# Half of an expert network's tiles run before the last batch is routed, with fills spread over three batches and a new order of the steps

### What does this kernel compute?

```python
xn = _layernorm(x, axis=-1)
x = x + _L0_attn_ref(xn, ...) + _L0_ffn_ref(xn, ...)
...
def _moe(x, router_w, router_b, w1, w2, w3):          # 4096 tokens, 8 experts, top 2
    logits = xf @ router_w + router_b
    vals, idx = jax.lax.top_k(logits, TOPK)
    scores = jax.nn.softmax(vals, axis=-1)
    oh = jax.nn.one_hot(idx, E, dtype=jnp.float32)
    pos = jnp.cumsum(jnp.cumsum(oh, axis=0), axis=1).astype(jnp.int32)
    emask = oh * (pos < cap)                            # cap = 512
    tmask = jnp.sum(emask, axis=-1)
    assign = jnp.einsum('tke,e->tk', emask, jnp.arange(E, dtype=jnp.float32)).astype(jnp.int32)
    m = jnp.max(assign, axis=-1)                        # one expert per token
    def ff(w1e, w2e, w3e):
        h = jax.nn.gelu(xf @ w2e * (xf @ w1e), approximate=False)
        return h @ w3e
    ...
    y = y_all[m, jnp.arange(n)]
    slot = jnp.where(tmask[..., None] > 0, y[:, None, :], xf[:, None, :])
    out = jnp.einsum('tkD,tk->tD', slot, scores)
h = x + _attention(_rmsnorm(x, g1), wq, wk, wv, wo)     # 16 heads of 64, causal, 512 tokens
return h + _moe(_rmsnorm(h, g2), router_w, router_b, w1, w2, w3)
```

### What was edited?

The experts run in two passes. After batch 6 is routed, the first 20 tiles (`EARLY = 5` rounds) are named from counts in which only blocks that are surely full are taken; they are loaded when batch 6's scatter has landed. Round 0 stands ahead of the step HG of the last batch, round 1 ahead of PC, and rounds 2, 3 and 4 with the two steps that drain them ahead of SC. The other 19 tiles (39 in all, not 40) are named after the last batch's R2 and run behind the last body as a second pipeline. Three moves of work between engines apply to every batch: the scaling of h1 goes from DVE to ACT (H1R) and POOL (HG), the running sums of G3 and P3 go from DVE to POOL, and P2 takes fewer DVE operations. The fills of `sorted_rows` go from 15 of 774 KB in the first batch to 45 of at most two blocks over three batches. The down weights are loaded by ACT's queue, the second factor uses three banks in place of four, and nearly every side step gets another place. Cut to its core:

```diff
-NS = -(-(B * NT + E - 1) // SG) * SG
-NG = NS // SG
+NS = B * NT + E - 1
+NG = -(-NS // SG)
+EARLY = 5
+NE = EARLY * SG
...
-NFILL, FILL = 15, 6
+FILLS = [(r + a, 2) for a in range(0, MOST, 2) for r in REGION]
+FILLS = FILLS[:2 * HQ] + [(REGION[0] + a, 2) for a in range(MOST, B * NT, 2)] + [(SPARE, 1)]
...
-    put(3, 3, ("EE", 0, 1), ("H1R", -1, 0))
+    put(2, 7, ("H1R", -1, 0), ("KH", 0, 1), ("Q", 0, 5))
+    put(3, 3, ("HG", -1, 0))
...
-    put(15, 5, ("SC", -1, 0))
+    put(15, 2, ("SC", -1, 0))
...
+        def rounds(which, kind):
+            if which != B:
+                return ()
+            return {"H1S": (-1,), "HG": (0,), "PC": (1,), "SC": (2, 3, 4, 5, 6)}.get(kind, ())
...
# SyncE
+            sp.wait_ge(s_expert, 1)
+            for i in range(EARLY):
+                at_ = fetch(i)
+                if i == 0:
+                    sp.wait_ge(s_scat, 16 * (B - 1) * NT)
...
+                load(i, at_)
+            sp.wait_ge(s_expert, 2)
+            for i in range(EARLY, NG):
+                at_ = fetch(i)
+                if i == EARLY:
+                    sp.wait_ge(s_scat, 16 * B * NT)
+                load(i, at_)
...
# GpSimd
-                    if kind == "D" and which == 0 and 1 <= i <= NFILL:
-                        pool.dma_start(blocks[(i - 1) * FILL:i * FILL].rearrange("t p w -> p t w"),
-                                       empty_row[:, :].unsqueeze(1).to_broadcast([P, FILL, W])).then_inc(s_zero, 16)
+                    if kind == "D" and (b + rel) * HQ + i < len(FILLS):
+                        first, n = FILLS[(b + rel) * HQ + i]
+                        pool.dma_start(blocks[first:first + n].rearrange("t p w -> p t w"),
+                                       empty_row[:, :].unsqueeze(1).to_broadcast([P, n, W])).then_inc(s_zero[b + rel], 16)
...
+                    if kind == "G3":
+                        pool.wait_ge(s_top, at("top", "G2", rel, 0))
...
+                        nc.gpsimd.tensor_tensor(tk[:, 0, :, 0], mx[:, 1, :], mx[:, 0, :], ALU.subtract).then_inc(s_dif, 1)
+                        nc.gpsimd.tensor_copy(ohc[:, 0], carry[:, :, :])
+                        link(nc.gpsimd.tensor_tensor(ohc[:, 1], carry[:, :, :], oh[:, 0], ALU.add))
+                        for n in range(2, NT):
+                            link(nc.gpsimd.tensor_tensor(ohc[:, n], ohc[:, n - 1], oh[:, n - 1], ALU.add))
+                        nc.gpsimd.tensor_tensor(carry[:, :, :], ohc[:, NT - 1], oh[:, NT - 1], ALU.add).then_inc(s_oh, 1)
...
+                    if kind == "HG":
+                        pool.wait_ge(s_scaled, at("scaled", "H1R", rel, 0))
+                        nc.gpsimd.tensor_tensor(xf, xf, row("g2").unsqueeze(1).to_broadcast([P, NT, D]), ALU.mult).then_inc(s_xf, 1)
...
# TensorE
+            def expert_round(i, first, end):
+                for pair in range(2):
+                    if first <= i < end:
+                        for k in range(2 * pair, min(2 * pair + 2, size(i))):
+                            factor(i, k)
+                    if first < i <= end:
+                        turn_hidden(i - 1, pair)
+                if i + 1 < end:
+                    turn_tokens(i + 1)
+                if first <= i - 2 < end:
+                    outputs(i - 2)
...
                 for kind, rel, i in order.steps[which]:
+                    for early in rounds(which, kind):
+                        if early < 0:
+                            turn_tokens(0)
+                        else:
+                            expert_round(early, 0, EARLY)
...
+            turn_tokens(EARLY)
+            for i in range(EARLY, NG + 2):
+                expert_round(i, EARLY, NG)
...
# ScalarE
+                    for early in rounds(which, kind):
+                        if early < 0:
+                            act.wait_ge(s_wo, HQ // 2 * B - 1)
+                            act.dma_start(wdown[:, :, :, :], w_down.rearrange("e (c p) n -> p e c n", p=P)).then_inc(s_wdown, 16)
+                            tokens(0)
+                        elif early < EARLY:
+                            expert_round(early, EARLY)
...
+                    elif kind == "H1R":
+                        if b + rel > 0:
+                            act.wait_ge(s_scat, 16 * NT * (b + rel))
+                        act.wait_ge(s_rstd, at("rstd", "H1S", rel, 0))
+                        for n in range(NT):
+                            last = nc.scalar.activation(xf[:, n, :], h1[:, n, :], ACT.Copy, scale=st[:, 7, n:n + 1])
+                        last.then_inc(s_scaled, 1)
...
# VectorE, at the end of R2
+                        if which >= B - 1:
+                            name_tiles(link, which - (B - 1))
+                            own = (s_expert, which - (B - 1) + 1)
```

More of the change, by code:

```diff
@@ new lines, in body_steps @@
+    put(6, 2, ("LG", -1, 0), ("LK", 0, 4), ("QH", 0, 6))
+    put(6, 6, ("Q", 0, 7))
+    put(6, 7, ("QL", 0, 6))
+    put(7, 0, ("XH", 1, 0))
+    put(7, 2, ("RR", 0, 3))
+    put(7, 3, ("G2", -1, 0))
+    put(7, 4, ("LO", 0, 1))
+    put(7, 5, ("QR", 0, 7))
+    put(7, 7, ("XL", 1, 0))
+    put(8, 0, ("XN", 1, 0), ("LK", 0, 5))
+    put(8, 2, ("ZO", 0, 0), ("WO", 0, 2))
+    put(8, 4, ("G3", -1, 0), ("QH", 0, 7), ("Q", 1, 0))
+    put(8, 5, ("LS", 0, 2))
+    put(8, 6, ("QL", 0, 7))
+    put(9, 2, ("LS", 0, 3), ("RR", 0, 4))
@@ L448, in attention_kernel @@
         s_chain = sem("s_chain")
+        s_route = sem("s_route")
+        s_chosen = sem("s_chosen")
         s_half = sem("s_half")
         s_setup = sem("s_setup")
-        s_act_end = sem("s_act_end")
-        s_zero = sem("s_zero")
-        s_tot = sem("s_tot")
+        s_wdown = sem("s_wdown")
+        s_zero = [sem(f"s_zero{q}") for q in range(-(-len(FILLS) // HQ))]
         s_expert = sem("s_expert")
@@ L705, in body @@
                 pool_own[0] = own
+            pool.wait_ge(s_setup, 1)
             run_bodies(pool, body)
             for i in range(NG):
-                for k in range(SG):
+                for k in range(size(i)):
                     pool.wait_ge(s_ys, i * SG + k + 1)
@@ L725, in split_product, with turn_tokens, factor @@
                 return nc.tensor.matmul(out_, ll, rh, start=False, stop=True)
+            expert_of = {}
+            def turn_tokens(i):
+                pe.wait_ge(s_xs[i], 16 * size(i))
+                if i > 0:
+                    pe.wait_ge(s_xstc, i)
+                for k in range(size(i)):
+                    last = nc.tensor.transpose(tile(bank[0], k), xs(i * SG + k)[:, 0:D], const("ident"))
+                last.then_inc(s_xst, 1)
+            def factor(i, k):
+                j = i * SG + k
+                if k == 0:
+                    if i in (0, EARLY):
+                        pe.wait_ge(s_expert, 1 if i == 0 else 2)
+                    if i == 0:
+                        pe.wait_ge(s_wexp, 16)
+                    for q in range(size(i)):
+                        expert_of[i, q] = pe.value_load(expert[0:1, i * SG + q:i * SG + q + 1], min_val=0, max_val=E - 1)
+                    pe.wait_ge(s_xstc, i + 1)
+                if j >= 3:
+                    pe.wait_ge(s_ehp, j - 2)
+                nc.tensor.matmul(bank[1 + j % 3][:, :], xsT[i % 2][:, k, :],
+                                 wup[:, bass.ds(expert_of[i, k], 1), :].rearrange("p e n -> p (e n)"),
+                                 start=True, stop=True).then_inc(s_eup, 1)
@@ new lines, in turn_hidden @@
+            def turn_hidden(i, pair):
+                if i * 2 + pair > 0:
+                    pe.wait_ge(s_ehtc, i * 2 + pair)
+                for k in range(2 * pair, min(2 * pair + 2, size(i))):
+                    pe.wait_ge(s_ehg, i * SG + k + 1)
+                    for c in range(2):
+                        last = nc.tensor.transpose(bank[4][:, (k % 2) * HID + c * P:(k % 2) * HID + (c + 1) * P],
+                                                   ehg[i % 2][:, k, c * P:(c + 1) * P], const("ident"))
+                last.then_inc(s_eht, 1)
@@ new lines, in outputs @@
+            def outputs(i):
+                if i == 0:
+                    pe.wait_ge(s_var, 4 * B)
+                    pe.wait_ge(s_wdown, 16)
+                else:
+                    pe.wait_ge(s_ys, SG * i)
+                for k in range(size(i)):
+                    pe.wait_ge(s_ehtc, i * 2 + k // 2 + 1)
+                    for c in range(2):
+                        o = (k % 2) * HID + c * P
+                        last = nc.tensor.matmul(tile(bank[5], k), eht[i % 2][:, k // 2, o:o + P],
+                                                wdown[:, bass.ds(expert_of[i, k], 1), c, :].rearrange("p e n -> p (e n)"),
+                                                start=(c == 0), stop=(c == 1))
+                last.then_inc(s_ey, 1)
@@ L876, in body @@
                     elif kind == "XF":
[L878 removed]
+                        pe.wait_ge(s_xf, at("xf", "HG", rel, 0))
                         for n in range(NT):
@@ L911, in _ @@
```

(104 more changed lines are left out.)

359 lines of the change are left out of this document (136 added, 223 removed), and 4 rows, old and new, of the table COUNTED.

### What does the profiler show before the change?

One profiled execution on the slowest core, in us unless ns is written; L12 is line 12 of the kernel. 1 busy time (PEld: TensorE's weight loads), 2 busy tenths in 40 slices (PEclk: granted clock), 3 DMA queues, 4 the chain that ended last, 5 costly groups with the idle time before them and its releaser, 6 DMA issues.

```text
span 1095.6 us, 19747 instructions
## 1 busy us (share of the span) xinstructions
PE 893.5 (82%) x6130; PEld 666.3 (61%) x6130; DVE 837.8 (76%) x1978; ACT 620.9 (57%) x1759; POOL 583.8 (53%) x566
## 2 busy tenths in 40 slices
PE   2459879799889988899889998999899698942993
PEld 1347647666666666676667676667666576631662
DVE  3248857999789878998899789978898679743562
ACT  1237646576566656675668556756666556601550
POOL 1337664476536744575467547645675447421255
PEclk9579899999989999999989999999899899965997
DMA  4486655624373246424733473347334642222420
GB/s 151 114 233 194 184 173 136 153 49 98 102 162 75 71 108 161 96 69 102 179 77 88 96 182 79 84 100 166 92 76 99 154 101 59 86 69 73 109 83 28
DMA packets 67127, 123.58 MB, mean 113 GB/s; under 512 B 14210, under 2 KB 24708, under 8 KB 65744
## 3 DMA queue, kind: packets, MB, share of 16 engines
q1 hardware_dynamic: 59936, 87.32, 32.1%
q10 hardware_dynamic: 1152, 16.78, 7.0%
q0 software_dynamic: 5936, 18.22, 4.8%
HBM read 30.65 MB, written 20.83 MB: 47 GB/s over the span
## 4 chain that ended last, share of the span: by engine, by line
PE 35%; DVE 18%; SPq 13%; DMA 12%; issue 10%; POOL 8%; ACT 3%; POOLq 0%; DVEq 0%; ACTq 0%
DMA r_swap<-r_sin 6%; SPq L569 5%; PE bank L792 5%; PE bank L779 5%; PE bank L764 3%; PE bank L932 3%; DVE negm L1164 3%; PE bank L765 3%; PE bank L802 2%; POOL rot L651 2%; SPq L588 2%; PE bank L723 2%; DMA klo<-row_l 2%; DVE row_out L1327 2%; SPq L589 2%
## 5 line engine op out<-in xcount | busy, mean ns | idle before, releaser
L1007 ACT ACTIVATE p_area<-bank,negm 128x128 f32<-128x128 f32 (+3 forms) x512 | 270.5, 529 | 176.4 <-DVE negm L1164 174.1
L764 PE MATMUL bank<-kh,qs 128*128 128x128 f32 (+3 forms) x512 | 206.5, 403 | 98.7 <-ACT p_area L1007 41.4
L1164 DVE TENSOR_REDUCE negm<-bank 128x1 f32<-128x128 f32 (+3 forms) x512 | 237.3, 477 | 53.8 <-PE bank L766 51.8
L1019 ACT ACTIVATE pt<-bank 128x384 f32<-128x384 f32 (+1 forms) x384 | 201.9, 526 | 95.2 <-PE bank L779 93.8
L779 PE MATMUL bank<-c_all,p_area 128*128 128x128 f32 x1280 | 211.9, 282 | 2.0 <-ACT pt L1019 2.0
L764 PEld LDWEIGHTS bank<-kh,qs 128*128 128x128 f32 x512 | 101.1, 197 | 135.3 <-ACT p_area L1007 72.5
L651 POOL TENSOR_TENSOR rot<-rot,r_swap 128x512 f32<-128x512 f32 x80 | 106.4, 1330 | 140.9 <-DMA r_swap<-r_sin 139.3
L765 PE MATMUL bank<-klo,qs 128*128 128x128 f32 (+3 forms) x512 | 169.7, 331 | 0.0
L669 POOL COPY rden_q<-rden 128x256 f32<-128x256 f32 x128 | 59.0, 461 | 194.9 <-DVE rden L1169 193.1
L792 PE MATMUL bank<-pt,v 128*64 128x512 f32 (+3 forms) x1024 | 152.0, 439 | 1.3 <-ACT v L989 1.3
L779 PEld LDWEIGHTS bank<-c_all,p_area 128*128 128x128 f32 x1280 | 145.5, 146 | 9.8 <-ACT pt L1019 3.3
(11 more groups left out here) (212 smaller groups left out, 1633.4 us busy)
## 6 DMA issues: line engine op xcount, KB each, us to landing
r_swap<-r_sin SPq DMA_DIRECT2D x320, 64.0 KB, 2.0
qs<-row_h SPq DMA_DIRECT2D x128, 128.0 KB, 2.3
qs<-row_l SPq DMA_DIRECT2D x128, 128.0 KB, 2.4
lin_area<-v_rows ACTq DMA_DIRECT2D x8, 2048.0 KB, 13.5
sorted_rows<-empty_row POOLq DMA_DIRECT2D x15, 774.0 KB, 5.7
kh<-row_h SPq DMA_DIRECT2D x64, 128.0 KB, 2.4
klo<-row_l SPq DMA_DIRECT2D x64, 128.0 KB, 2.4
p_area<-sorted_rows SPq DMA_DIRECT2D x29, 129.0 KB, 2.1
```

What stands on the lines that cost most here:

```text
L764: nc.tensor.matmul(bk[:, 0:w], tile(qs[:, n % NQ, :], qt), kh[:, n // G, 0:w], start=True, stop=False)
L1007: nc.scalar.activation(prob[:, n % NH, QOFF[qt]:QOFF[qt] + w], score_bank[scored(b, rel, n, qt)][:, 0:w], ACT.Exp, bias=negm[:, n % NH, qt ...
L1019: nc.scalar.activation(pt[:, n % NH, POFF[js[0]]:POFF[js[0]] + w], turn_bank[(n * 3 + piece) % 2][:, 0:w], ACT.Copy).then_inc(s_p, 1)
L1164: v.tensor_reduce(negm[:, n % NH, qt:qt + 1], score_bank[scored(b, rel, n, qt)][:, 0:(qt + 1) * P], AX.X, ALU.max, negate=True).then_inc(s ...
```

### How long did it take before?

| | value |
|---|---|
| median of the timed runs | 1099.11 us |
| the profiled execution | 1097.44 us, span 1095.6 us |
| PE busy | 893.5 us (82%) |
| DVE busy | 837.8 us (76%) |
| ACT busy | 620.9 us (57%) |
| POOL busy | 583.8 us (53%) |
| granted TensorE clock, mean | 0.933 |
| chain that ended last, by engine | PE 35%, DVE 18%, SP's queue 13%, DMA 12%, issue 10%, POOL 8%, ACT 3% |

### What was predicted before the run?

The prediction took the tail as bound by a chain of short steps, then TensorE's rounds, and the middle by nearly full TensorE and VectorE. Sum: 1099 - 4 + 3 - 9 - 4 = 1085 us, range 1058 to 1107.

### Faster or slower?

The kernel now needs 6.4% less time.

The kernel after takes 1030.13 us in the median of 4 runs (1029.05 to 1032.45), the kernel before beside it 1100.51 us: a ratio of 0.9359, 95% interval 0.9307 to 0.9412. That is 70 us, where 14 were forecast.

A forecast was written before the change was run, and what follows sets the result against it.

The forecast's parts named there:

- the tail: Behind the last attention product: 19 us lost before routing ends, 23 gained after it, net about 4 us faster.
- the naming: Late in the last batch body: naming the early tiles on VectorE gives 3 us back.
- the middle: Seven batches, TensorE and VectorE near nine tenths busy: 1 to 1.5 us less period each, 9 us in sum.
- the fills: In the beginning, where TensorE is busy 94 of 120 us: spreading the fills of `sorted_rows` gains 4 us.
- the moved work: Per batch, about 3.5 us of VectorE work goes to engines with room.
- the string: Chain of short VectorE and TensorE steps in the last batch's routing, from 974.3 to 991.6; sums on GpSimd lengthen it.
- The slow rival: Two rounds delay last routing by 35 us, not 19, and batches gain nothing: about 1107 us; slower overall given 0.16.

### Why was the prediction right in direction and far off in size?

The prediction had 1085 us, 14 below the 1099 that it started from, from four terms: 4 us from the tail, 3 lost to the naming of tiles on VectorE, 9 from the middle, 4 from the fills. The kernel took 1030.1 us, 70 below.

**The main cause.** The eight batch bodies went from 925.1 to 861.1 us because the new order of the steps and the relief of VectorE work together. In steps: the new order alone shortens them by 30.8 us, all the rest of the diff but the moves (fills, two passes, a shorter routing step) on top of it by 11.4, and the moves of work off VectorE on top of both by 21.8. With the new order put alone into the kernel before, it took 1066.75 us: 32 us gained. With the moves of work from VectorE alone, 1092.74 us: 7 gained. With the moves taken out of the kernel after, 1056.17 us: there they are worth 26. And with 21 dead VectorE operations per batch added to the kernel after, 1072.56 us: 42 lost for 49.9 us more of VectorE's busy time. So in the old order VectorE's load hardly counts (61.3 us of relief in the bodies gave 9.9 us), and in the new one it counts almost one for one (26.1 us of busy time for 21.8 us of the bodies, 49.9 for 44.7). The load reaches the time where TensorE waits for VectorE to read a projection out of its bank: 2.0 us in the kernel after, 11.6 with the moves taken out, 27.2 with the dead operations.

| kernel | time, us | bodies, us | VectorE busy in them | TensorE idle in them | tail, us |
|---|---|---|---|---|---|
| before | 1100.5 | 925.1 | 768.7 | 112.0 | 128.3 |
| before, with the moves | 1092.7 | 915.2 | 707.3 | 100.9 | 131.2 |
| before, with the new order | 1066.8 | 894.3 | 774.2 | 87.5 | 125.6 |
| after, moves undone | 1056.2 | 882.9 | 779.5 | 75.6 | 125.5 |
| after, old fills | 1036.4 | 867.4 | 742.2 | 67.1 | 123.3 |
| after, one pass | 1035.9 | 858.6 | 749.7 | 62.1 | 133.1 |
| after | 1030.1 | 861.1 | 753.4 | 66.8 | 124.6 |
| after, dead work added | 1072.6 | 905.8 | 803.3 | 94.6 | 124.4 |

**The step that failed: the middle, 9 us.** It missed in three ways. First, the diff puts nearly every side step in another place, and the sum had no term for that at all; it was measured at 32 us alone and is the ground on which the moves pay. Second, the moved work was taken as 3.5 us a batch, and VectorE was relieved of 8.8. Third, it was priced at about a third of its duration ("1 to 1.5 us of period" for 3.5 us of work), on the argument that TensorE and VectorE are both near nine tenths busy. That share could not tell what the relief is worth: in the old order a sixth of it (9.9 of 61.3 us) reached the length of the bodies, in the new one more than four fifths (21.8 of 26.1). With the moves alone the bodies became 9.9 us shorter, close to the 9 forecast, but that is luck: a load more than twice as large met a share half as large.

**The size of the moved work.** The 3.5 us per batch were the durations in the tail, where GpSimd is idle. In the middle the same operations are longer. In the kernel before, one batch's running sums and what GpSimd did beside them:

```profile
569.85 0.59 DVE L1364 COPY ohc<-carry 128x16 f32<-128x16 f32 x1
570.36 0.42 DVE L1365 TENSOR_TENSOR ohc<-carry,oh 128x16 f32<-128x16 f32 x1
570.81 2.43 DVE L1367 TENSOR_TENSOR ohc<-ohc,oh 128x16 f32<-128x16 f32 x2
573.27 1.20 DVE L1368 TENSOR_TENSOR carry<-ohc,oh 128x16 f32<-128x16 f32 x1
...
570.70 1.29 POOL L697 TENSOR_TENSOR lin_area<-lin_area,qk_l 128x512 f32<-128x512 f32 x1
571.92 1.28 POOL L697 TENSOR_TENSOR r_a<-r_a,qk_l 128x512 f32<-128x512 f32 x1
573.15 1.29 POOL L643 TENSOR_TENSOR row_l<-rot,row_h 128x512 fp32r<-128x512 f32 x1
```

An addition of 16 elements per partition takes 1.2 us here, the length of one GpSimd operation, and 0.17 us in the tail. The scaling of h1 took 3.39 us in this batch and 1.14 in the tail. In the kernel before, the moved steps took 63.8 us of the bodies. This is why VectorE's busy time in them fell by 61.3 us with the moves alone, 8.8 in each of the seven batches that are routed there, and not 3.5. In the new order, with the moves taken out again, the same steps took 43.7 us. The Trainium skill, page "SBUF — State Buffer", section "Who interferes with whom", says that a VectorE instruction with two inputs in SBUF contends with a GpSimd instruction that reads SBUF. The page's section "Summary: rules for kernel authors" in the Trainium skill says that the second of the two to issue is blocked until the first is finished. The trace agrees, with 1.20 us against 0.17: the last two additions end at 573.2 and 574.5 us, two of GpSimd's operations at 573.2 and 574.4.

**What the order took away.** This part is read from traces and was not run by itself. In the kernel before TensorE stood still for 12.8 us in the first batch and for 9.0 in the last, both times ahead of a score product:

```profile
877.24 0.45 PE L764 MATMUL bank<-kh,qs 128*128 128x128 f32 x1 [9.04 <-issue]
```

The transfers issued shortly before it, four of query rows (`qs`) by SyncE's queue and a load of 2 MB (`lin_area`) by ScalarE's:

```profile
862.89 0.50 SPq L576 DMA_DIRECT2D qs<-row_h  x1
863.43 0.60 SPq L577 DMA_DIRECT2D qs<-row_l  x1
863.71 0.52 ACTq L1044 DMA_DIRECT2D lin_area<-v_rows  x1
864.07 0.60 SPq L578 DMA_DIRECT2D qs<-row_l  x1
864.72 0.60 SPq L579 DMA_DIRECT2D qs<-row_h  x1
```

The load landed after 12.9 us, at 876.6. The two transfers of 128 KB ahead of it landed after 2.2 and 2.4 us, the two behind it after 12.7 and 12.4, at 876.8 and 877.1, and the score product starts at 877.24. In the first batch the query rows issued just behind the same load landed after 13.2 to 15.0 us, the last at 76.6, and the product starts at 76.69; fills of `sorted_rows` were on their way there too.

With the new order alone both waits are gone: behind the first score product TensorE's longest wait in the bodies is 7.1 us, and the first and the last batch are 6.9 and 7.6 us shorter, together 14.5 of the 30.8. In the kernel after the load still costs something. In the fifth batch it is issued at 488.9 and meets the transfers of a projection, one of which took 13.6 us; GpSimd waits 8.6 us for it, ScalarE 8.0 for GpSimd and TensorE 6.5 for ScalarE, the longest in that kernel's bodies behind the first score product.

**The tail: net right by luck, both sides too large.** Forecast were 19 us lost ahead of the end of routing and 23 gained behind it; measured were 11.8 and 15.5, so 3.7 net for the 4 forecast. With one pass in the kernel after, it took 1035.9 us. Round 0 held the routing up as foreseen, at a granted clock of 0.55: the transposes of the scaled rows start 17.4 us behind the last attention product, against 8.3 before, which makes 9.1 of the 11.8 us. Round 1, which was priced like it, stands behind it at a granted clock of 0.84, and from those transposes to the end of routing only 2.7 us were lost. The sums on GpSimd were to lengthen the string; as a whole it did not grow, with one pass it took 22.4 us against 24.3 before. Behind the end of routing all three pieces were longer than counted: 33.6 us and not 29 to the first late product, 26.7 and not 25 for four round distances, 28.2 and not 27 from the start of the last round.

**The naming: near.** The forecast had 3 us lost in the last body; without the early naming that body is 4.2 us shorter (116.0 against 120.2). In the kernel after TensorE waits 3.4 us there for the VectorE step behind the naming.

**The fills: near.** Forecast 4 us; with the old fills put back the kernel took 1036.4 us, 6 more, with overlapping intervals. In the trace the first batch pays 11.7 us for them, and 6.3 us remain over all eight.

**A slip in the sum.** The slow rival, with 16 us more lost in the tail and no gain of 9 in the middle, was put at 1107 us; by its own terms it comes to 1110.

**What stays open.** Which of the many moved steps carry the 32 us of the order was not separated. That the query rows came late because of the 2 MB load is read from their order in time, and no run moved the load alone; the first and the last batch hold under half of what the order gained, and the fourth alone 8.4 us, for which no single cause was found. The fills and the two passes, at 6 us each, are not clear of the spread of the runs. The shorter routing step, the down weights on ScalarE's queue, the three banks and the tile less were never run apart. The dead operations hold up what stands behind them in VectorE's list as well as adding load, and this was not separated either.

### What carries over to other kernels?

When a diff rearranges an in-order list of steps, the rearrangement needs a term of its own, even if it moves no work: list the waits over 2 us of the pacing engine and ask which of them the new order takes away. Before pricing relief of a busy engine, ask whether its freed time would reach the end or turn into a wait; a cheap test is to add dead work to that engine and see how much of it appears in the time. Take the durations of small operations from the stretch in which they run, not from a quiet tail.

### What was not expected of the hardware?

Additions on VectorE of 128x16 elements took 1.20 us each beside GpSimd's 1.3 us operations and 0.17 us alone, a factor of 7. Two transfers of 128 KB issued just behind a 2 MB load of another queue landed after 12.7 and 12.4 us, the two just ahead of it after 2.2 and 2.4. And with one round of expert products and the next, TensorE's granted clock stayed at 0.84 between 930 and 940 us in the routing of the last batch, with TensorE busy 6.3 us of 10; with 2.5 us of 10 busy in the kernel before, and with 2.4 in the kernel after with one pass, the clock there was 0.50, the lower of its two levels.
